# The order of the first loads of a gated cross-attention and mixture-of-experts kernel

## The chip, the cores and the metric

The kernel runs on one core of one Trainium2 chip. The metric is the device time of one launch in microseconds (us); smaller is better. A core has five engines that matter here: TensorE (PE in the profile, with its weight loads listed apart as PEld), VectorE (DVE), ScalarE (ACT), GpSimd (POOL) and SyncE (SP). SP only issues transfers. ACT and POOL can issue transfers too, between their own work. All transfers run on the core's 16 DMA engines.

## The reference

For 16 batch rows of 128 tokens with 256 features (2048 tokens in all), the block computes a gated linear-attention step and then a routed feed-forward step:

```
xn  = layernorm(x)
q   = feature_map(xn @ Wq.T);  gate = sigmoid(xn @ Wg.T + bg)
k,v = split(ctx @ Wkv.T);      k = feature_map(k)        # 16 heads of 16
kv  = sum_s k[s] v[s];  z = 1 / (q . sum_s k[s] + eps)
x   = x + tanh(g_xattn) * ((q @ kv * z) * gate) @ Wo.T
xn2 = layernorm(x)
x   = x + tanh(g_ffn) * (shared(xn2) + sum over 2 of 16 experts, picked by a grouped top-k)
```

`feature_map(t)` is `t + 1` for positive `t` and `exp(t)` otherwise. Each expert is `silu(xn2 @ w1) @ w2` with 176 hidden columns.

## The kernel before

The work is written out by hand, one program for each engine, with semaphores between them. There are three stages.

Stage 1 goes over eight pairs of batch rows (256 tokens each). For each pair, PE projects the context to keys and values (`project`, line 1172), turns the normalised rows (`transpose_first`, line 1163), projects query and gate (`project_q_gate`, line 1224), sums the key-value summary (`summarize`) and applies it (`attend`). ACT evacuates (`front`, line 639, and `back`, line 671), DVE builds the features and masks the summary (`step_of_pair`, line 960), and POOL computes the reciprocal deviations of the layer norms (`norm_scale`, line 488). Pairs 0 and 1 multiply in plain fp32. From pair 2 on, products are made of high and low parts; POOL makes the parts of the weights while pairs 0 and 1 run (`split_weight`, line 516). The routing of stage 2 begins inside stage 1. Stage 2 sends rows to their experts through DRAM, and stage 3 runs 47 expert tiles and adds the results.

The change concerns the very start: what is loaded, on which queue and in what order. SP (lines 389 to 393) and ACT (lines 601 to 608) each issue a list of loads, and each of the two queues is served in the order of issue. Nothing else sets the order. The consumers wait on one semaphore for each load: `s_ctx` (context of pair 0), `s_wkv` (key and value weights), `s_x0` (rows of pair 0), `s_x` (rows of pairs 1 and 2), `s_x_late` (the other rows), `s_wq`, `s_wg`, `s_wo`, `s_gw`, `s_cst` (the table of constants, of which the first 128 columns are the identity matrix used for transposes) and `s_small` (gate bias and two scalars, three small loads that share a count of 48).

PE's program starts with `project(0, True)`, then waits for the constants, then `transpose_first(0)`. The first matmul needs the context and the whole of the key and value weights:

```
for t in range(2):
    for k in range(KC):
        last = mm(ps_kv[:, 512 * t:512 * t + 2 * D], ctx_sb[:, k, t * P:(t + 1) * P], wkv_sb[:, k, :],
```

After `project(0)`, SP issues the context of pair 1 and parts of the expert weights (line 407 on). ACT normalises the rows of pair 0 (`first_norm(0)`), waits for the small loads, takes tanh of the two scalars, waits for two small constants (`s_setup`) and then enters `front(0)`. DVE needs the small loads for half the gate bias (line 1020), which stands ahead of its statistics of pair 1 (line 1022).

Of the kernel before, what the change touches and what calls it, by code (L numbers as in the profile page):

```python
# [26 lines left out]
P = 128  # L27
# [31 lines left out]
def moe_block_kernel(nc, x, ctxT, g_xattn, g_ffn, wqT, wgT, bg, wkvT, woT, gate_wT, w1, w2, sw1, sw2,  # L59
# [33 lines left out]
    with ExitStack() as ctx:  # L93
# [3 lines left out]
        def sem(name):  # L97
            return ctx.enter_context(nc.semaphore(name))
# [180 lines left out]

        s_cst = sem("consts_loaded")  # L280
        s_x0 = sem("x_first_loaded")
        s_x = sem("x_of_pairs_1_and_2_loaded")
        s_x_late = sem("x_rest_loaded")
        s_ctx = sem("ctx_loaded")
        s_wkv = sem("wkv_loaded")
        s_wq = sem("wq_loaded")
# [101 lines left out]
        def _(sp):  # L388
            sp.dma_start(ctx_sb[:, :, :], ctxT_v[:, :, 0:TOK]).then_inc(s_ctx, 16)
            sp.dma_start(wkv_sb[:, :, :], wkvT.rearrange("(k p) n -> p k n", p=P)).then_inc(s_wkv, 16)  # L390
            sp.dma_start(x_all[:, 2:6, :], x_v[:, 2:6, :]).then_inc(s_x, 16)
            sp.dma_start(wg_sb[:, :, :], wgT.rearrange("(k p) n -> p k n", p=P)).then_inc(s_wg, 16)
            sp.dma_start(x_all[:, 6:B, :], x_v[:, 6:B, :]).then_inc(s_x_late, 16)
# [88 lines left out]
        def _(pool):  # L482
            nc.gpsimd.memset(minus_one[:, :], -1.0).then_inc(s_all_sent, 1)
            nc.gpsimd.memset(eps[:, :], LN_EPS)
            nc.gpsimd.memset(minus_half[:, :], -0.5).then_inc(s_half, 1)
            pool.wait_ge(s_half, 1)

# [28 lines left out]
            def split_weight(n):  # L516
                whole, hi, lo, loaded = ((wkv_sb, wkv_hi, wkv_lo, s_wkv), (wq_sb, wq_hi, wq_lo, s_wq),
                                         (wg_sb, wg_hi, wg_lo, s_wg))[n]
                pool.wait_ge(loaded, 16)
                high_part(whole[:, :, :], hi)  # L520
                pool.wait_ge(s_hi, n + 1)
                low_part(whole[:, :, :], hi, lo, s_w_lo)
# [77 lines left out]
        def _(act):  # L600
            act.dma_start(x_all[:, 0:2, :], x_v[:, 0:2, :]).then_inc(s_x0, 16)
            act.dma_start(cst[:, :], consts).then_inc(s_cst, 16)
            act.dma_start(wq_sb[:, :, :], wqT.rearrange("(k p) n -> p k n", p=P)).then_inc(s_wq, 16)
            act.dma_start(bg_sb[:, :], bg).then_inc(s_small, 16)
            act.dma_start(gates[:, 0:1], g_xattn.partition_broadcast(P)).then_inc(s_small, 16)
            act.dma_start(gates[:, 1:2], g_ffn.partition_broadcast(P)).then_inc(s_small, 16)
            act.dma_start(wo_sb[:, :, :], woT.rearrange("(k p) n -> p k n", p=P)).then_inc(s_wo, 16)
# [26 lines left out]
            nc.scalar.activation(tg[:, :], gates[:, :], ACT.Tanh).then_inc(s_tanh, 1)  # L634
            act.wait_ge(s_setup, 2)

            kv_v = ps_kv[:, :].rearrange("p (t n) -> p t n", t=2)
# [48 lines left out]

            front(0, True, False)
            back(0, True)
            first_norm(1)
# [470 lines left out]
        def _(pe):  # L1160
# [11 lines left out]
            def project(i, first):  # L1172

                pe.wait_ge(s_ctx, 16 * (i + 1))
                if not first:
                    pe.wait_ge(s_sk, i)
                for t in range(2):
                    for k in range(KC):
                        last = mm(ps_kv[:, 512 * t:512 * t + 2 * D], ctx_sb[:, k, t * P:(t + 1) * P], wkv_sb[:, k, :],  # L1179
                                  start=(k == 0), stop=(k == KC - 1))  # L1180
                last.then_inc(s_kv_ps, 1)
# [96 lines left out]

            pe.wait_ge(s_wkv, 16)
            def logits(j):  # L1280
# [24 lines left out]
            project(0, True)  # L1305
            pe.wait_ge(s_cst, 16)
            transpose_first(0)
# [233 lines left out]
```

## Time and profile before

| what | value |
|---|---|
| median of 3 runs | 250.24 us (250.19 to 252.75) |
| profiled execution | 251.37 us |
| its span | 249.5 us |
| granted TensorE clock, mean over the span | 0.969 |
| PE busy | 219.7 us (88%) |
| DVE, ACT, POOL busy | 144.4, 109.2, 128.0 us |
| moved by DMA | 35.44 MB, mean 142 GB/s |

The span is the time between the first and the last instruction of the profiled execution; 1.9 us of its 251.37 us lie outside. Times in rows are in us from the start of the span. A load's landing is the moment when its semaphore is complete; the DMA view gives the time from issue to landing. "Lxxx" is a line of the kernel.

### The profile page before, as it was taken

The page shows a single profiled execution, that of the slowest core. Times are in us where ns is not written, and L with a number is a line of the kernel's source. Part 1 is how long each engine was busy: PE and PEld are TensorE (multiplying, and loading weights), DVE is VectorE, ACT ScalarE, POOL GpSimd, SP SyncE. Part 2 cuts the span into 40 slices and gives each one's busy share as a digit, 9 for nine tenths or more (in the row PEclk, how much of TensorE's full clock was granted, in tenths as well). Part 3 has the DMA queues.
Part 4 walks back from the last instruction along what each step waited for, and adds up shares of the span by engine and source line. Part 5 has one row for each costly group of instructions (what it writes and reads, how often), then busy time and mean ns, then how long its engine had stood idle before and what let it go on. Part 6 is the DMA issues. An engine that isn't in the chain of part 4 may idle for free.

```text
span 249.5 us, 4940 instructions
## 1 busy us (share of the span) xinstructions
PE 219.7 (88%) x1332; PEld 186.0 (75%) x1333; DVE 144.4 (58%) x427; ACT 109.2 (44%) x243; POOL 128.0 (51%) x169
## 2 busy tenths in 40 slices
PE   0688999999979897999999989999999999999700
PEld 0265889898959795875766879999998999899500
DVE  1145455455958688666886945454544444454693
ACT  0353648475648381716773543333333333333000
POOL 0865072525343682826677884755455445545610
PEclk9999999999999999799999999999999999999955
DMA  6793505041322092102133787866544433114998
GB/s 204 249 322 89 156 6 159 17 143 45 115 80 78 16 270 99 64 24 84 42 107 125 224 217 217 238 193 172 180 127 117 136 108 105 53 51 131 330 294 296
DMA packets 33566, 35.44 MB, mean 142 GB/s; under 512 B 4566, under 2 KB 31112, under 8 KB 33547
## 3 DMA queue, kind: packets, MB, share of 16 engines
q1 hardware_dynamic: 26912, 24.58, 34.3%
q0 software_dynamic: 3792, 8.43, 9.5%
q10 hardware_dynamic: 2843, 2.19, 2.9%
q8 instruction: 10, 0.16, 0.3%
q14 instruction: 9, 0.07, 0.1%
HBM read 22.41 MB, written 14.73 MB: 149 GB/s over the span
## 4 chain that ended last, share of the span: by engine, by line
PE 62%; DVE 14%; POOL 6%; issue 6%; DMA 6%; ACT 3%; SPq 2%; DVEq 0%; ACTq 0%; POOLq 0%
PE ps_nd L1415 11%; PE ps_o L1433 8%; PE ps_g L1433 8%; PE ps_kv L1424 4%; PE ps_kv L1179 4%; PE ps_o L1242 4%; DMA wkv_sb<-in_wkvT 3%; POOL sent_rows L556 3%; DVE x_all L1156 3%; PE ps_kv L1190 2%; PE ps_t L1405 2%; PE ps_q L1202 2%; PE ps_q L1405 2%; DVE stats L803 2%; PE ps_g L1202 2%
## 5 line engine op out<-in xcount | busy, mean ns | idle before, releaser
L589 POOL DMA_INDIRECT expert_out<-y_sb,xg x47 | 46.7, 993 | 38.1 <-DVE y_sb L1133 36.2
L556 POOL DMA_INDIRECT sent_rows<-pay,slot_u x28 | 32.2, 1149 | 12.4 <-issue 6.5
L1415 PE MATMUL ps_nd<-w_sb,xnT 128*128 (+1 forms) x188 | 35.8, 313 | 0.7 <-ACT xnT L776 0.7
L1125 DVE COPY xn<-ps_kv 88x256 f32<-88x256 f32 x47 | 19.8, 420 | 23.9 <-PE ps_kv L1424 23.9
L1415 PEld LDWEIGHTS ps_nd<-w_sb,xnT 128*128 128x128 f32 x188 | 28.2, 190 | 1.0 <-ACT early L723 0.9
L1433 PE MATMUL ps_o<-w_sb,xn 88*128 (+1 forms) x96 | 24.8, 381 | 0.0
L1433 PE MATMUL ps_g<-w_sb,xn 88*128 (+1 forms) x92 | 23.7, 379 | 0.0
L514 POOL TENSOR_TENSOR ctx_lo<-ctx_sb,ctx_hi 128x512 fp32r<-128x512 f32 x6 | 8.3, 1390 | 25.9 <-ACT ctx_hi L621 25.9
L783 ACT ACTIVATE h_sb<-ps_nd 128x176 f32<-128x176 f32 x47 | 14.9, 318 | 12.6 <-PE ps_nd L1415 12.6
L1133 DVE TENSOR_SCALAR y_sb<-ps_o,xg 128x256 f32<-128x256 f32 x24 | 11.6, 484 | 12.1 <-PE ps_o L1433 12.1
L819 DVE SCALAR_TENSOR_TENSOR kv_space<-kv_space 128x512 f32<-128x512 f32 x8 | 6.3, 789 | 21.2 <-ACT kv_space L654 21.2
L776 ACT COPY xnT<-ps_q 128x256 f32<-128x256 f32 x24 | 8.9, 372 | 21.6 <-PE ps_q L1405 21.6
L1424 PE MATMUL ps_kv<-cst,h_sb 128*88 128x128 f32 x94 | 17.9, 273 | 0.0
L776 ACT COPY xnT<-ps_t 128x256 f32<-128x256 f32 x23 | 8.6, 374 | 21.2 <-PE ps_t L1405 21.2
L614 ACT ACTIVATE pay<-x_all,shift,rstd (+1 forms) x16 | 8.8, 594 | 20.7 <-POOL shift L498 20.7
L1133 DVE TENSOR_SCALAR y_sb<-ps_g,xg 128x256 f32<-128x256 f32 x23 | 11.1, 484 | 11.4 <-PE ps_g L1433 11.4
L1433 PEld LDWEIGHTS ps_o<-w_sb,xn 88*128 88x128 f32 x96 | 16.3, 190 | 1.7 <-issue 0.4
L1433 PEld LDWEIGHTS ps_g<-w_sb,xn 88*128 88x128 f32 x92 | 15.6, 190 | 1.2
L1179 PE MATMUL ps_kv<-wkv_sb,ctx_sb 128*128 128x512 f32 x16 | 9.1, 724 | 8.3 <-DMA wkv_sb<-in_wkvT 8.3
L493 POOL TENSOR_TENSOR less_mean<-mv,minus_one 128x2 f32<-128x2 f32 x16 | 3.2, 198 | 25.9 <-DVE mv L808 24.8
L1242 PE MATMUL ps_o<-wo_sb,q_space 128*128 128x256 f32 x64 | 15.6, 387 | 0.0
L1363 PE MATMUL ps_nd<-w_sb,kv_space 88*128 88x256 f32 x64 | 14.6, 380 | 0.0
(181 smaller groups left out, 510.8 us busy)
## 6 DMA issues: line engine op xcount, KB each, us to landing
xg<-sent_rows SPq DMA_DIRECT2D x47, 129.0 KB, 2.3
w_sb<-in_w SPq DMA_DIRECT2D x32, 176.0 KB
early<-expert_out SPq DMA_DIRECT2D x16, 256.0 KB, 6.4
ctx_sb<-in_ctxT SPq DMA_DIRECT2D x8, 256.0 KB, 2.8
out_x<-x_all SPq DMA_DIRECT2D x8, 256.0 KB, 3.0
sent_rows<-pad_row SPq DMA_DIRECT2D x12, 129.0 KB, 2.7
early<-in_x SPq DMA_DIRECT2D x1, 1280.0 KB, 15.8
expert_out<-y_sb,xg POOLq DMA_INDIRECT x47, 2.8
```

The lines of the kernel that those rows point to most:

```text
L556: pool.indirect_dma_start(sent_rows, bass.IndirectOffsetOnAxis(ap=slot_u[:, k, b:b + 1], axis=0), row, None).then_inc(s_sent[k][chunk], 16)
L589: pool.indirect_dma_start(expert_out, bass.IndirectOffsetOnAxis(ap=xg[:, t % RING, D:D + 1].bitcast(U32), axis=0), y_sb[:, t % YRING, :], ...
L776: nc.scalar.copy(xgT[:, u % 2, :], ps_xT[u % 2]).then_inc(s_xT, 1)
L783: nc.scalar.activation(h_sb[:, u % 2, :], ps_h[u % 2], ACT.Silu).then_inc(s_h, 1)
L1125: V.tensor_copy(hT[:, u % 2, :], ps_hT[u % 2]).then_inc(s_hT, 1)
L1133: V.tensor_scalar(y_sb[:, y_slot, :], ps_y[u % 2], xg[:, slot, D + 1:D + 2], None, ALU.mult).then_inc(s_y, 1)
L1179: last = mm(ps_kv[:, 512 * t:512 * t + 2 * D], ctx_sb[:, k, t * P:(t + 1) * P], wkv_sb[:, k, :], start=(k == 0), stop=(k == KC - 1))
L1242: last = mm(ps_o[:, t * D:(t + 1) * D], aT[:, k, t * P:(t + 1) * P], wo_sb[:, k, :], start=(k == 0), stop=(k == KC - 1))
L1363: last = mm(ps_down[h][:, t * D:(t + 1) * D], hsT[:, g % 2, n, rows], w2_sb[:, at:at + D], start=(n == 0), stop=(n == 1))
L1415: last = mm(ps_h[u % 2], xgT[:, u % 2, k * P:(k + 1) * P], w1_sb[:, bass.ds(e * (KC * HID) + k * HID, HID)], start=(k == 0), stop=(k == KC ...
L1424: last = nc.tensor.transpose(ps_hT[u % 2][:, h * P:(h + 1) * P], h_sb[:, u % 2, h * HH:(h + 1) * HH], ident)
L1433: last = mm(ps_y[u % 2], hT[:, u % 2, h * P:(h + 1) * P], w2_sb[:, bass.ds(e * (2 * D) + h * D, D)], start=(h == 0), stop=(h == 1))
```

## The change

The key and value weights are loaded in two halves, the first 128 input features on SP's queue behind the context, the others on ACT's queue behind the rows of pair 0, each with its own semaphore. PE takes the products of pair 0 by half (both token tiles with half 0, then both with half 1) and waits for each half on its own. The identity is loaded apart from the other constants. Query weights move from ACT's queue to SP's, gate weights from SP's to ACT's, and the rest of the constants from ACT's to SP's. The three small loads are issued by POOL. ACT's wait for the two small constants moves from ahead of `front(0)` to behind it.

```
         @block.sync
             sp.dma_start(ctx_sb[:, :, :], ctxT_v[:, :, 0:TOK]).then_inc(s_ctx, 16)
-            sp.dma_start(wkv_sb[:, :, :], wkvT.rearrange("(k p) n -> p k n", p=P)).then_inc(s_wkv, 16)
+            sp.dma_start(wkv_sb[:, 0, :], wkvT[0:P, :]).then_inc(s_wkv[0], 16)
+            sp.dma_start(wq_sb[:, :, :], wqT.rearrange("(k p) n -> p k n", p=P)).then_inc(s_wq, 16)
+            sp.dma_start(cst[:, P:], consts[:, P:]).then_inc(s_cst, 16)
             sp.dma_start(x_all[:, 2:6, :], x_v[:, 2:6, :]).then_inc(s_x, 16)
-            sp.dma_start(wg_sb[:, :, :], wgT.rearrange("(k p) n -> p k n", p=P)).then_inc(s_wg, 16)
             sp.dma_start(x_all[:, 6:B, :], x_v[:, 6:B, :]).then_inc(s_x_late, 16)
...
             nc.gpsimd.memset(minus_half[:, :], -0.5).then_inc(s_half, 1)
+            pool.dma_start(bg_sb[:, :], bg).then_inc(s_small, 16)
+            pool.dma_start(gates[:, 0:1], g_xattn.partition_broadcast(P)).then_inc(s_small, 16)
+            pool.dma_start(gates[:, 1:2], g_ffn.partition_broadcast(P)).then_inc(s_small, 16)
             pool.wait_ge(s_half, 1)
...
-                pool.wait_ge(loaded, 16)
+                for loaded in parts:
+                    pool.wait_ge(loaded, 16)
...
         @block.scalar
             act.dma_start(x_all[:, 0:2, :], x_v[:, 0:2, :]).then_inc(s_x0, 16)
-            act.dma_start(cst[:, :], consts).then_inc(s_cst, 16)
-            act.dma_start(wq_sb[:, :, :], wqT.rearrange("(k p) n -> p k n", p=P)).then_inc(s_wq, 16)
-            act.dma_start(bg_sb[:, :], bg).then_inc(s_small, 16)
-            act.dma_start(gates[:, 0:1], g_xattn.partition_broadcast(P)).then_inc(s_small, 16)
-            act.dma_start(gates[:, 1:2], g_ffn.partition_broadcast(P)).then_inc(s_small, 16)
+            act.dma_start(wkv_sb[:, 1, :], wkvT[P:2 * P, :]).then_inc(s_wkv[1], 16)
+            act.dma_start(cst[:, 0:P], consts[:, 0:P]).then_inc(s_ident, 16)
+            act.dma_start(wg_sb[:, :, :], wgT.rearrange("(k p) n -> p k n", p=P)).then_inc(s_wg, 16)
             act.dma_start(wo_sb[:, :, :], woT.rearrange("(k p) n -> p k n", p=P)).then_inc(s_wo, 16)
             act.dma_start(gw_sb[:, :, :], gate_wT.rearrange("(k p) n -> p k n", p=P)).then_inc(s_gw, 16)
...
-            act.wait_ge(s_setup, 2)
...
             front(0, True, False)
+            act.wait_ge(s_setup, 2)
             back(0, True)
...
-                for t in range(2):
-                    for k in range(KC):
+                for k in range(KC):
+                    if first:
+                        pe.wait_ge(s_wkv[k], 16)
+                    for t in range(2):
                         last = mm(ps_kv[:, 512 * t:512 * t + 2 * D], ctx_sb[:, k, t * P:(t + 1) * P], wkv_sb[:, k, :],
...
-            pe.wait_ge(s_wkv, 16)
...
             project(0, True)
-            pe.wait_ge(s_cst, 16)
+            pe.wait_ge(s_ident, 16)
             transpose_first(0)
```

On SP at the start of the program, before (`early` holds the rows x):

```order
L389 DMA ctx_sb<-in_ctxT 128x2x256
L390 DMA wkv_sb<-in_wkvT 128x2x512
L391 DMA early<-in_x 128x4x256
L392 DMA wg_sb<-in_wgT 128x2x256
L393 DMA early<-in_x 128x10x256
```

and now:

```order
L390 DMA ctx_sb<-in_ctxT 128x2x256
L391 DMA wkv_sb<-in_wkvT 128x512
L392 DMA wq_sb<-in_wqT 128x2x256
L393 DMA cst<-in_consts 128x574
L394 DMA early<-in_x 128x4x256
L395 DMA early<-in_x 128x10x256
```

The rows of pairs 1 and 2 (128x4x256) now stand fifth on SP's queue instead of third; half of the key and value weights stands where the whole stood.

On POOL at the start of the program, before:

```order
L485 MEMSET minus_half 128x2
L493 ISA
L493 TENSOR_TENSOR less_mean<-mv,minus_one 128x2 [waits ln1_aggr,minus_half_set]
L494 TENSOR_TENSOR var<-mv,eps 128x2
L496 TENSOR_TENSOR rstd<-var,minus_half 128x2 [waits ln1_var]
L498 TENSOR_TENSOR shift<-less_mean,rstd 128x2 [waits rstd1_ready]
L511 TENSOR_TENSOR wkv_hi<-wkv_sb,cst 128x1024 [waits wkv_loaded,consts_loaded]
```

and now:

```order
L487 MEMSET minus_half 128x2
L488 DMA bg_sb<-in_bg 128x2
L489 DMA gates<-in_g_xattn 128x1
L490 DMA gates<-in_g_ffn 128x1
L498 ISA
L498 TENSOR_TENSOR less_mean<-mv,minus_one 128x2 [waits ln1_aggr,minus_half_set]
L499 TENSOR_TENSOR var<-mv,eps 128x2
L501 TENSOR_TENSOR rstd<-var,minus_half 128x2 [waits ln1_var]
L503 TENSOR_TENSOR shift<-less_mean,rstd 128x2 [waits rstd1_ready]
L516 TENSOR_TENSOR wkv_hi<-wkv_sb,cst 128x1024 [waits wkv_loaded_1,wkv_loaded_0,consts_loaded]
```

Three DMA issues now stand ahead of the first layer norm's scale on POOL, which ACT's `first_norm(0)` and then PE's first transposes wait for.

On PE at the start of the program, before:

```order
L1179 MATMUL ps_kv<-wkv_sb,ctx_sb 128x512 [waits ctx_loaded,wkv_loaded]
L1179 MATMUL ps_kv<-wkv_sb,ctx_sb 128x512 x3
L1168 MATMUL ps_t<-cst,xn 128x128 [waits xn_ready,consts_loaded]
L1168 MATMUL ps_t<-cst,xn 128x128 x3
L1234 MATMUL ps_q<-xnT,wq_sb 128x256 [waits xnT_ready,wg_loaded,wq_loaded]
```

and now:

```order
L1184 MATMUL ps_kv<-wkv_sb,ctx_sb 128x512 [waits wkv_loaded_0,ctx_loaded]
L1184 MATMUL ps_kv<-wkv_sb,ctx_sb 128x512
L1184 MATMUL ps_kv<-wkv_sb,ctx_sb 128x512 [waits wkv_loaded_1]
L1184 MATMUL ps_kv<-wkv_sb,ctx_sb 128x512
L1171 MATMUL ps_t<-cst,xn 128x128 [waits xn_ready,identity_loaded]
L1171 MATMUL ps_t<-cst,xn 128x128 x3
L1239 MATMUL ps_q<-xnT,wq_sb 128x256 [waits xnT_ready,wg_loaded,wq_loaded]
```

The first matmul now waits for the context and half 0 alone; half 1 is waited for two matmuls later, and the transposes wait for the identity instead of the whole table.

## Rows read from the trace of the kernel before

**Rows 1.** The page: the span.
```profile
span 249.5 us, 4940 instructions
```

**Rows 2.** Chain of waits, start to 60 us: start, length, what the chain was in.
```profile
0.72 0.46 SPq L389
...
1.23 7.06 DMA wkv_sb<-in_wkvT
...
8.33 5.52 PE ps_kv L1179 x8
13.85 0.45 PE ps_t L1168 x4
...
14.39 0.59 ACT xnT L646
...
18.24 0.98 DVE q_space L826
...
19.91 0.74 DVE sk_space L837
...
22.38 3.44 PE ps_kv L1179 x8
```

**Rows 3.** DMA view, issues in 1 to 14 us: queue, KB, us to landing.
```profile
early<-in_x SPq DMA_DIRECT2D x1, 512.0 KB, 10.4
cst<-in_consts ACTq DMA_DIRECT2D x1, 351.0 KB, 6.2
...
ctx_sb<-in_ctxT SPq DMA_DIRECT2D x1, 256.0 KB, 3.9
```

**Rows 4.** Windows: length, busy time of PE to POOL, PEclk, DMA share, GB/s.
```profile
2.00:4.00 2.00, 0.00 (x0) 0.00 (x0) 0.00 (x0) 0.00 (x0) 0.00 (x0) 1.00 0.84 236
4.00:6.00 2.00, 0.00 (x0) 0.00 (x0) 1.06 (x6) 0.00 (x0) 0.00 (x0) 1.00 0.98 347
6.00:8.00 2.00, 0.00 (x0) 0.00 (x0) 0.53 (x6) 1.48 (x2) 1.26 (x4) 1.00 1.06 367
8.00:10.00 2.00, 1.67 (x2) 0.84 (x3) 0.70 (x6) 0.90 (x2) 1.58 (x1) 1.00 0.61 170
```

**Rows 5.** Timeline: start, length, engine, line, operation, and the wait before it.
```profile
1.27 0.48 ACTq L602 DMA_DIRECT2D cst<-in_consts  x1
1.75 0.46 SPq L391 DMA_DIRECT2D early<-in_x  x1
...
6.10 0.19 POOL L493 TENSOR_TENSOR less_mean<-mv,minus_one 128x2 f32<-128x2 f32 x1 [5.22 <-DVE mv L808]
...
7.81 1.09 ACT L614 ACTIVATE xn<-early,shift,rstd 128x256 f32<-128x256 f32 x2
...
10.39 2.35 POOL L514 TENSOR_TENSOR wkv_lo<-wkv_sb,wkv_hi 128x1024 fp32r<-128x1024 f32 x1
11.06 0.34 PEld L1179 LDWEIGHTS ps_kv<-wkv_sb,ctx_sb 128*128 128x128 f32 x1 [0.52 <-issue]
11.91 0.25 PEld L1179 LDWEIGHTS ps_kv<-wkv_sb,ctx_sb 128*128 128x128 f32 x1 [0.52 <-issue]
...
13.42 0.20 ACT L634 ACTIVATE tg<-gates 128x2 f32<-128x2 f32 x1 [4.52 <-DMA gates<-in_g_ffn]
...
14.05 0.39 SPq L410 DMA_DIRECT2D ctx_sb<-in_ctxT  x1
...
14.44 0.12 DVE L1027 TENSOR_SCALAR half_tg<-tg 128x1 f32<-128x1 f32 x1
...
16.07 1.46 DVE L819 SCALAR_TENSOR_TENSOR kv_space<-kv_space 128x512 f32<-128x512 f32 x1 [1.51 <-ACT kv_space L654]
```

**Rows 6.** Timeline of POOL: its first DMA issue, and the longest of 32.
```profile
87.13 1.19 POOL L556 DMA_INDIRECT sent_rows<-pay,slot_u  x1 [0.18 <-issue]
...
140.72 4.37 POOL L556 DMA_INDIRECT sent_rows<-pay,slot_u  x1 [0.30 <-issue]
```

**Rows 7.** DMA view, issues in 14 to 15 us: the context of pair 1.
```profile
ctx_sb<-in_ctxT SPq DMA_DIRECT2D x1, 256.0 KB, 5.9
```

More of the change, by code:

```diff
@@ L280, in moe_block_kernel @@
         s_cst = sem("consts_loaded")
+        s_ident = sem("identity_loaded")
         s_x0 = sem("x_first_loaded")
@@ L284, in moe_block_kernel @@
         s_ctx = sem("ctx_loaded")
-        s_wkv = sem("wkv_loaded")
+        s_wkv = [sem(f"wkv_loaded_{k}") for k in range(KC)]
         s_wq = sem("wq_loaded")
@@ L516, in split_weight @@
             def split_weight(n):
-                whole, hi, lo, loaded = ((wkv_sb, wkv_hi, wkv_lo, s_wkv), (wq_sb, wq_hi, wq_lo, s_wq),
-                                         (wg_sb, wg_hi, wg_lo, s_wg))[n]
-                pool.wait_ge(loaded, 16)
+                whole, hi, lo, parts = ((wkv_sb, wkv_hi, wkv_lo, s_wkv), (wq_sb, wq_hi, wq_lo, [s_wq]),
+                                        (wg_sb, wg_hi, wg_lo, [s_wg]))[n]
+                for loaded in parts:
+                    pool.wait_ge(loaded, 16)
                 high_part(whole[:, :, :], hi)
```

## The prediction

> **What bounds the kernel now.** I read the page first for the span, 249.5 us [rows 1]; the execution's own 251.37 us lie 1.9 above it. The 250.24 median is 1.1 below this execution, so the sum below is made as a difference, against 251.37, and then taken off the median.
>
> Then the chain of waits over the start [rows 2]. It should be read as a relay: SP issues the context (0.72), then the chain sits in the load of the key and value weights from 1.23 to 8.29, then in `project(0)` on PE (8.33 to 13.85), the transposes, the copy of them by ACT (14.39), the query features on DVE (18.24), the masked summary (19.91), and `project(1)` at 22.38. Every piece follows from the one ahead. So PE has nothing to do for 8.33 us, and the last thing missing there is one load. Whatever that load gains, the pieces behind it gain, if no other load or engine takes its place; later stages hang on these pieces by semaphores, not on the clock on the wall.
>
> Third, what else was moved while PE waited. The rates [rows 4] give 0.472 MB by 4.0 us, 1.166 by 6.0, 1.900 by 8.0. PE needed the context and the weights, 0.79 MB, and the rows of pair 0, 0.26 MB. The rest was the table of constants, query weights and rows of pairs 1 and 2, which the two queues put in between. That is the room for this change.
>
> **The change part by part.**
>
> 1. *Weights in halves.* Now 256 KB of context and 256 KB of half 0 stand first on SP's queue, the rows of pair 0 and half 1 on ACT's. With both queues drawing alike, half 0 is through when 4 x 256 KB = 1.049 MB have moved, at 4.0 + (1.049 - 0.472) / 0.347 = 5.66 us [rows 4]. A landing comes later than that. The context landed at 0.72 + 3.9 = 4.62 [rows 2, 3], where 0.524 MB (it and the rows of pair 0) were through at 4.15: 0.5 later. The constants landed at 1.27 + 6.2 = 7.47 [rows 3, 5]; ACT's 607 KB up to there, doubled, is 1.243 MB, through at 6.21: 1.3 later. The weights landed at 8.29; SP's 768 KB doubled is 1.573 MB, through at 7.11: 1.2 later. So half 0 lands between 5.66 + 0.5 = 6.2 and 5.66 + 1.3 = 7.0. I take 6.6, nearer the later rows, since it is second on its queue as they were. PE starts at 6.6 instead of 8.3: **1.7 us** (1.3 to 2.1).
>
> 2. *Order of the products.* The same eight matmul passes, 5.52 us [rows 2]; half 1 is needed after four of them, 4 x 0.85 = 3.4 us later (11.06 to 11.91 is one slow pass [rows 5]), at 10.0, and should land by 7.0. Cost nothing; its cover is 3 us. The passes are slow at first: eight take 3.44 us in `project(1)` [rows 2], so about five of the first eight ran at half pace, though the granted clock reads 1.00 (2.4 GHz) in every window shown [rows 4]. The trace does not show how long the slow stretch lasts from another start. Bounds: none slow, 3.44 (2.1 gained), or all eight, 6.8 (1.3 lost). I take 5.52 again, as PE is as idle ahead of it as before, and keep both ends.
>
> 3. *Identity apart.* 576 KB on ACT's queue, doubled 1.18 MB, by the same reckoning in at 7.4. The transposes come at 6.6 + 5.52 = 12.1. Nothing; cover 4.7.
>
> 4. *Rest of the constants, rows of pairs 1 and 2, later.* The constants are now behind 768 KB on SP, 1055 KB with them. Before, 768 KB were in at 8.29 and 1280 KB (the rows of pairs 1 and 2) at 1.75 + 10.4 = 12.15 [rows 3, 5]; between these, 10.5. POOL then splits the weights, which took until 12.74, 4.45 us from the landing [rows 5]: now until 14.9, and 1.4 more for the scale of pair 1, 16.3. DVE waits for that ahead of the masked summary, at 19.91 - 1.7 = 18.2: cover 1.9. The rows of pairs 1 and 2 stand at 1567 KB; on the same line 14.3, though that line contains the slow stretch 8 to 10 us [rows 4]. From there to the end of half_tg takes 1.1 (13.42 to 14.56 [rows 5]), so DVE could begin the key features at 15.4 instead of 16.07 - 1.7 = 14.4, and end them 1.46 later at 16.9, against 16.5 for the query features. Cost 0 to 0.4; I take 0, since that line is the slow case.
>
> 5. *Small loads on POOL.* Three issues stand ahead of the first scale, which now starts at 6.10 [rows 5]. POOL's first issue took 1.19 us, 0.30 apart [rows 6]: 3 x 1.5 from 0.9 is 5.4, cover 0.7. Behind that there is more: the rows of pair 0 are normalised at 8.90 [rows 5] and PE needs them at 12.1, 3.2 us. At the longest row, 4.37 each, POOL is free at 14.9 and the rows come at 17.7, 3.9 late against 13.85. I take 1.5, as three loads of 1 KB or less have little to wait for, and the 4.37 stands alone among 32. The small loads landed last at 13.4 before, when tanh started [rows 5]; even that would leave the copy at 12.6 only 1 us late.
>    The Trainium skill's "GPSIMD Engine Reference", section "Instruction dispatch", says the first call to freshly loaded code on GpSimd costs about 6 us with nothing to see for it. By that rule the estimate is the second rival below. This trace's first issue at 87.13 has 0.18 us ahead of it and no such gap [rows 6].
>
> 6. *ACT and SP.* Two issues fewer on ACT and one more on SP; both lists end well before either engine is needed. Nothing. ACT's wait moved behind `front(0)` was not last before: tanh at 13.42, copy at 14.39. Nothing.
>
> 7. *What is late next.* The context of pair 1 is issued after `project(0)` but queued behind all of SP's loads; it landed at 14.05 + 5.9 = 19.95 [rows 5, 7] and is needed at 22.38 - 1.7 = 20.7. SP's list ahead of it grows by 31 KB, so cover is some 0.6 us. A gain above 2.4 us at this place would need it earlier.
>
> **Sum.** 1.73 at the start, nothing given back: 251.37 - 1.7 = 249.7 for an execution like the profiled one, 250.24 - 1.7 = **248.5** for the median. Its own range, from term 1 and the 0.4 of term 4, is 248.1 to 249.4.
>
> **The rivals.**
>
> - *The small loads get in the way.* While ACT's queue handled its three small loads the rate fell to 170 GB/s [rows 4]; now they run beside the weights. From 4.0 us the missing 0.577 MB would take 3.4 us at 170 instead of 1.7 at 347: half 0 at 7.4 + 1 = 8.4, no gain, 250.2. Against it: the fall came long after these loads were issued, and the trace does not say whose fault it was. A chance of 0.20.
> - *A gap on POOL's first issue.* 6 us more, and POOL is free at 11.4, the rows of pair 0 are normalised 2.8 later at 14.2, the transposes 0.35 later than before: 250.6. This is the Trainium skill's rule of term 5. Chance 0.06.
> - *PE runs fast from sooner on.* Up to 2.1 us of term 2 on top, held by term 7 near 2.4 in all unless that load is earlier too: 246.4 to 247.7. Nothing in the rows speaks for it but the unknown; 0.12.
> - *POOL's issues are slow, and the kernel is slower.* The point from which it decides is 3.4 us from issue to issue: then POOL is free at 11.1 and the rows of pair 0 come at 13.9, as late as the transposes were before. At 4.37 each, 0.30 apart, it is 250.24 + 3.9 = 254.1. One row in 32 speaks for it. Chance 0.07.
>
> The forecast keeps 0.55.
>
> **How the numbers follow.** A measurement of this kernel can tell about 1% (2.5 us) from no change. Faster by over 1% (under 247.7): most of the third rival and the far end of the forecast, 0.19. Slower by over 1%: the last rival, 0.07. The rest, 0.74, is within 1%. The range takes the forecast, the first two rivals and the near part of the third: 247.0 to 250.8, with about 0.18 outside.
>
> **What would show it.** PE's first matmul near 6.6 us, waiting for half 0, and no gap between the second and third pass pairs; transposes near 12.1 straight behind; `project(1)` near 20.7 without a wait for the context. A first matmul at 8 us or later means the loads weren't freed; one at 6.6 with transposes that wait for the normalised rows means POOL; the rate in 4 to 8 us tells of the small loads. The prediction is wrong if PE's start gains and `project(1)` does not.

## The result and the profile after

The changed kernel takes **254.70 us** (median of four executions, 254.32 to 256.78), the kernel before 250.22 (four executions beside them). The ratio is 1.018, with an interval of 1.010 to 1.025: it is slower, by about 4.5 us, where the forecast was 248.5 with a range to 250.8. The profiled execution took 254.75 us, with a span of 252.8 against 249.5 before [rows 1].

I read the start on PE first, since the change is there. This is the timeline of PE (start, length, engine, line, operation, and in brackets the idle time before it with what ended it):

```profile
6.10 5.24 PE L1184 MATMUL ps_kv<-wkv_sb,ctx_sb 128*128 128x512 f32 x8 [6.10 <-DMA wkv_sb<-in_wkvT]
...
12.91 1.97 PE L1239 MATMUL ps_q<-xnT,wq_sb 128*128 128x256 f32 x8 [1.14 <-DMA wg_sb<-in_wgT]
...
19.41 2.06 PE L1258 MATMUL ps_kv<-v_sb,kv_space 128*128 128x136 f32 x8 [2.80 <-issue]
22.47 2.15 PE L1270 MATMUL ps_nd<-sk_space,q_space 128*128 128x136 f32 x8 [1.01 <-DVE sk_space L840]
...
25.27 4.13 PE L1184 MATMUL ps_kv<-wkv_sb,ctx_sb 128*128 128x512 f32 x8
```

PE begins 2.2 us sooner than before (6.10 against 8.33 [rows 2]) and is still ahead at the query products, 12.91 against 15.12. Then it stands still for 2.80 us ahead of `summarize(0)`, and `project(1)` begins at 25.27. The timeline of the kernel before has it at 22.22 (22.38 in the chain of rows 2):

```profile
22.22 3.60 PE L1179 MATMUL ps_kv<-wkv_sb,ctx_sb 128*128 128x512 f32 x8
```

"issue" as the cause of the 2.80 us says only that the profile saw no releaser; what PE needs there is the key features (`kv_space`) from DVE. So the next view is DVE, in the same columns:

```profile
12.36 0.23 DVE L1008 CAST ones_b<-cst 128x128 bf16<-128x128 f32 x1 [6.33 <-DMA cst<-in_consts]
12.51 1.92 DVE L1009 CAST tri_b<-cst 128x128 bf16<-128x128 f32 x1
...
14.50 2.39 DVE L1013 COPY head_mask<-cst 128x128 f32<-128x128 f32 x1
...
17.44 0.17 DVE L1023 TENSOR_SCALAR half_bg<-bg_sb 128x2 f32<-128x2 f32 x1
...
18.61 0.69 DVE L822 SCALAR_TENSOR_TENSOR kv_space<-kv_space 128x512 f32<-128x512 f32 x1
```

DVE's list of small copies starts when the constants land, at 12.36, and ends with half_bg at 17.6: 5.2 us. `tri_b` and `head_mask` took 1.92 and 2.39 us; in the kernel before the same two took 0.22 each, and POOL's first pass of the split began only behind them:

```profile
7.62 0.22 DVE L1006 CAST tri_b<-cst 128x128 bf16<-128x128 f32 x1
...
7.91 0.22 DVE L1010 COPY head_mask<-cst 128x128 f32<-128x128 f32 x1
...
8.42 1.89 POOL L511 TENSOR_TENSOR wkv_hi<-wkv_sb,cst 128x1024 fp32r<-128x1024 f32 x1 [0.91 <-DMA wkv_sb<-in_wkvT]
```

The reason for the lengths in the changed kernel stands on its POOL:

```profile
1.35 0.74 POOL L488 DMA_DIRECT2D bg_sb<-in_bg  x1 [0.46 <-issue]
...
6.12 0.20 POOL L498 TENSOR_TENSOR less_mean<-mv,minus_one 128x2 f32<-128x2 f32 x1 [2.93 <-DVE mv L811]
...
12.41 1.93 POOL L516 TENSOR_TENSOR wkv_hi<-wkv_sb,cst 128x1024 fp32r<-128x1024 f32 x1 [4.86 <-DMA cst<-in_consts]
14.42 2.38 POOL L519 TENSOR_TENSOR wkv_lo<-wkv_sb,wkv_hi 128x1024 fp32r<-128x1024 f32 x1
```

POOL's split of the key and value weights waits for the constants too, so both engines were released by one landing, and each of the two long copies ends when a pass of POOL ends (14.43 beside 14.34, 16.89 beside 16.80). ACT is behind it:

```profile
11.80 0.20 ACT L638 ACTIVATE tg<-gates 128x2 f32<-128x2 f32 x1 [3.13 <-DMA gates<-in_g_ffn]
...
17.64 0.60 ACT L678 ACTIVATE q_space<-ps_q 128x512 f32<-128x512 f32 x1 [3.69 <-DVE half_bg L1023]
```

Why the constants were so late is told by the DMA view (destination and source, queue, KB, us from issue to landing) and the windows (length; busy time of PE, PEld, DVE, ACT, POOL with their instructions; granted clock of PE; DMA share; GB/s):

```profile
early<-in_x SPq DMA_DIRECT2D x1, 512.0 KB, 12.2
cst<-in_consts SPq DMA_DIRECT2D x1, 287.0 KB, 10.1
...
gates<-in_g_xattn POOLq DMA_DIRECT2D x1, 0.5 KB, 7.1
gates<-in_g_ffn POOLq DMA_DIRECT2D x1, 0.5 KB, 9.1
```

```profile
6.00:8.00 2.00, 1.90 (x3) 0.90 (x4) 0.03 (x2) 0.42 (x1) 1.27 (x4) 1.00 0.59 170
8.00:10.00 2.00, 2.00 (x5) 0.91 (x4) 0.00 (x0) 0.67 (x2) 0.00 (x0) 1.00 0.53 180
...
18.00:20.00 2.00, 0.59 (x3) 0.62 (x4) 1.93 (x7) 1.45 (x4) 1.34 (x2) 0.88 0.83 156
20.00:22.00 2.00, 1.46 (x7) 1.14 (x6) 0.97 (x3) 0.89 (x2) 1.88 (x3) 0.50 0.15 46
22.00:24.00 2.00, 1.53 (x7) 1.56 (x8) 0.48 (x3) 0.20 (x1) 1.84 (x5) 0.50 0.62 180
24.00:26.00 2.00, 2.00 (x8) 1.61 (x8) 1.20 (x4) 0.43 (x1) 1.84 (x4) 0.50 0.00 0
```

The fall of the rate that the kernel before has at 8 to 12 us (170 GB/s [rows 4], then 210) now lies at 6 to 10 us, when the constants are under way. And after PE's pause the granted clock is 0.50 (1.2 GHz instead of 2.4) for some 6 us: the summary takes 2.06 us and the attention 2.15 where before they took 1.09 and 1.16.

One sum holds for all kernels of this study: the profiled execution's time less the start of `project(1)` in the timeline is 227.7 to 229.5 us in all sixteen (229.2 before, 229.5 after). So what was lost or won lies ahead of `project(1)`, to within the 1.8 us between these sums.

### The profile page after: what moved, and what is told of

It reads as the page before. It is cut to its first block, busy times and chain, and to the rows that moved or that the text cites. A ratio compares the mean times of both kernels' runs of the same rounds, so it can differ in the third digit from the quotient of the medians.

```text
span 252.8 us, 4942 instructions
## 1 busy us (share of the span) xinstructions
PE 222.5 (88%) x1332; PEld 188.2 (74%) x1333; DVE 147.1 (58%) x427; ACT 109.1 (43%) x243; POOL 130.6 (52%) x172
## 3 DMA queue, kind: packets, MB, share of 16 engines
q10 hardware_dynamic: 2555, 2.15, 2.7%
## 4 chain that ended last, share of the span: by engine, by line
PE 69%; DVE 13%; issue 5%; DMA 4%; POOL 3%; ACT 2%; ACTq 1%; DVEq 0%; POOLq 0%
PE ps_nd L1419 11%; PE ps_o L1437 8%; PE ps_g L1437 8%; PE ps_nd L1367 6%; DMA wg_sb<-in_wgT 4%; PE ps_kv L1428 4%; PE ps_o L1247 4%; DVE x_all L1159 3%; PE ps_kv L1354 3%; PE ps_kv L1258 2%; PE ps_kv L1195 2%; PE ps_q L1409 2%; PE ps_nd L1270 2%; PE ps_t L1409 2%; PE ps_q L1207 2%
## 5 line engine op out<-in xcount | busy, mean ns | idle before, releaser
L786 ACT ACTIVATE h_sb<-ps_nd 128x176 f32<-128x176 f32 x47 | 14.9, 317 | 12.6 <-PE ps_nd L1419 12.6
L1136 DVE TENSOR_SCALAR y_sb<-ps_o,xg 128x256 f32<-128x256 f32 x24 | 11.6, 484 | 12.1 <-PE ps_o L1437 12.1
L822 DVE SCALAR_TENSOR_TENSOR kv_space<-kv_space 128x512 f32<-128x512 f32 x8 | 5.5, 693 | 20.6 <-ACT kv_space L656 20.6
```

The lines of the kernel that those rows point to most:

```text
L786: nc.scalar.activation(h_sb[:, u % 2, :], ps_h[u % 2], ACT.Silu).then_inc(s_h, 1)
L1136: V.tensor_scalar(y_sb[:, y_slot, :], ps_y[u % 2], xg[:, slot, D + 1:D + 2], None, ALU.mult).then_inc(s_y, 1)
```

## The experiments

The theory: the loss comes from one place. The constants, put fourth on SP's queue and slowed by the fall in the rate, release DVE's copies and POOL's split together; DVE waits for POOL, half_bg and the key features come late, PE stops, and its clock drops. The rivals: the lateness of the loads alone; the halves and the new order of the products; POOL's issues (these the profile itself answers: POOL's first scale began at 6.12, as before). Each group below takes one link. "Start" is that of `project(1)` in the timeline, 22.22 before and 25.27 after.

### What makes the rate fall

**Gates set in place.**

```
-            pool.dma_start(gates[:, 0:1], g_xattn.partition_broadcast(P)).then_inc(s_small, 16)
-            pool.dma_start(gates[:, 1:2], g_ffn.partition_broadcast(P)).then_inc(s_small, 16)
+            nc.gpsimd.memset(gates[:, 0:2], 1.0).then_inc(s_gset, 1)
```

> The changed kernel without the two broadcast loads of the gate scalars: GpSimd sets them to 1.0, so the output has other gate factors. Theory (the broadcast loads slow every load beside them: 170 and 180 GB/s between 6 and 10 us): with them gone the rate stays near 340 GB/s, the constants land near 9.5, the rows of pairs 1 and 2 near 11.5, the key features at 14, no half clock: 248 to 249 us. Rival (the rate falls for another reason, such as the order of large loads): the dip stays, constants near 12.3, 254.7 us.

Measured: 248.64 us, ratio 0.989 (0.983 to 0.995). The rate was 364 and 369 GB/s in the two windows, the constants landed 6.3 us after their issue instead of 10.1, the late rows of x 12.1 instead of 16.0; start 20.27. So the two loads of half a KB each cause the fall.

**The same pieces from different addresses.**

```
+            pool.dma_start(gates[:, 0:1], consts[:, 0:1], allow_slow_non_contiguous=True).then_inc(s_small, 16)
+            pool.dma_start(gates[:, 1:2], consts[:, 1:2], allow_slow_non_contiguous=True).then_inc(s_small, 16)
```

> The two broadcast loads, which read one 4-byte number 128 times, are replaced by loads of one column of the constants table each: again 128 pieces of 4 bytes, but from 128 different addresses; all else is the changed kernel (the gate factors are other numbers, so the output is not the reference's). If the fall in the DMA rate comes from 128 reads of one address, it goes away: over 340 GB/s from 6 to 10 us, the constants' rest lands near 8.5 us, the time is near that of the kernel with the gates set in place, 248.6. If it comes from the many tiny pieces, or from the place in the queues, the fall stays: near 170 to 180 GB/s from 6 to 10 us, constants at about 12, and the time is near that of the changed kernel, 254.7.

Measured: 248.91 us, ratio 0.991 (0.988 to 0.995), start 20.99. Windows, and the DMA view of those loads:

```profile
6.00:8.00 2.00, 1.80 (x2) 0.84 (x3) 0.09 (x3) 0.36 (x1) 1.26 (x4) 1.00 1.01 341
8.00:10.00 2.00, 2.00 (x4) 0.93 (x3) 0.77 (x2) 0.82 (x3) 0.72 (x1) 1.00 1.10 369
```

```profile
gates<-in_consts POOLq DMA_DIRECT2D x2, 0.5 KB, 5.7
```

As many pieces of 4 bytes on the same queue, but no fall. What is left as its cause is 128 reads of one address.

**The same in the kernel before** (on ACT's queue, where it has these loads):

> The kernel before with its two broadcast loads replaced by loads of one column of the constants table each (128 different addresses; the output has other gate factors). If 128 reads of one address make the fall in the rate, it goes away here too (8 to 12 us: over 330 GB/s instead of 170 and 210), the small loads land near 9 to 10 instead of 13.4, so ACT's copy goes with the transposes' end. The constants and weights landed ahead of the fall in the kernel before, so little hung on it: the copy of the transposes comes 0 to 0.5 us earlier (14.39 before), but wg lands earlier (14.55 before), half_bg near 9: 249.5 to 251, and the changed kernel's loss was then a fall moved onto loads that something waits for. If the fall was costing this kernel as well: under 249.

Measured: 250.53 us, ratio 0.998 (0.996 to 1.001), start 21.80. In its windows the fall is gone there too:

```profile
8.00:10.00 2.00, 2.00 (x3) 0.90 (x4) 2.00 (x4) 0.48 (x1) 1.92 (x2) 1.00 1.15 330
10.00:12.00 2.00, 2.00 (x3) 0.67 (x2) 1.84 (x3) 0.20 (x1) 2.00 (x1) 1.00 1.15 331
```

So the kernel before had the fall and hardly paid for it: what it waited for had landed already. The change put the fall and the constants into the same four microseconds.

### Which part of the change costs

**Constants third, ahead of the query weights.**

```
+            sp.dma_start(cst[:, P:], consts[:, P:]).then_inc(s_cst, 16)
             sp.dma_start(wq_sb[:, :, :], wqT.rearrange("(k p) n -> p k n", p=P)).then_inc(s_wq, 16)
-            sp.dma_start(cst[:, P:], consts[:, P:]).then_inc(s_cst, 16)
```

> The changed kernel with one swap on SP: the rest of the constants third, the query weights fourth. Theory (late constants: they land at 12.31, VectorE's constant copies then overlap with GpSimd's weight split and stretch from 0.9 to 4.8 us, the key features come 2.5 us late, PE idles 2.8 us and falls to half clock): the constants land near 9.6, the copies end by 15, the key features wait for the rows of pairs 1 and 2 (14.9) and come at 16.1, PE's gap shrinks from 2.8 to under 1 us, the clock stays at 2.4 GHz: 254.7 - 2.5 - 2.9 = 249.3 us. Rival (ScalarE's wait for the half bias behind front(0) is what stops it, whatever the order of the loads): 254 us. Rival (query weights, now fourth, come at 12.3 and stop PE): project_q_gate not before 12.4, no loss, since it begins at 12.9 now.

Measured: 249.88 us, ratio 0.997 (0.992 to 1.001), start 20.58. The rate still falls (167, 209 GB/s), but the constants land 7.2 us after their issue. In DVE's timeline the copies still wait for POOL, only early enough:

```profile
9.11 1.92 DVE L1009 CAST tri_b<-cst 128x128 bf16<-128x128 f32 x1
...
11.10 2.38 DVE L1013 COPY head_mask<-cst 128x128 f32<-128x128 f32 x1
...
14.03 0.16 DVE L1023 TENSOR_SCALAR half_bg<-bg_sb 128x2 f32<-128x2 f32 x1
```

Swapping two lines puts the time about 5 us under the changed kernel's (0.997 against 1.018 of the kernel before).

**The halves alone**, put into the kernel before: half 0 on SP, half 1 on ACT behind the rows of pair 0, products by half; everything else as before.

> The kernel before with one part of the change alone: the key and value weights in two halves, half 0 on SP's queue and half 1 on ACT's behind the rows of pair 0, and the products in the order of the halves. Constants in one piece third on ACT's queue, the small loads behind them on ACT's queue, ACT's wait for the setup where it was. My theory (late constants are what loses the time): PE starts near 6.1 us as in the changed kernel; the constants land near 9, so the copies of DVE stand beside the split of the weights less than in the changed kernel; ACT's wait ahead of the first rows lets the transposes' copy go at about 13.7 as before, so that most of the start's gain is lost there: 249 to 250.5. The rival (halves and the new order of products themselves cost what was lost, as PE's clock has more pauses): 252 or more, with windows at a granted clock of 0.50 between 18 and 28 us.

Measured: 250.76 us, ratio 1.001 (0.997 to 1.004), start 22.27. PE began at 5.94, 2.4 us sooner than before, and nothing of it arrived. ACT's timeline shows where it stopped:

```profile
13.74 0.20 ACT L636 ACTIVATE tg<-gates 128x2 f32<-128x2 f32 x1 [5.03 <-DMA gates<-in_g_ffn]
13.95 0.59 ACT L648 COPY xnT<-ps_t 128x512 f32<-128x512 f32 x1
```

The transposes were done near 11.9; their copy stood behind the tanh, which waits for the small loads. The rival that blames the halves falls: they cost nothing, but alone they give nothing. DVE's two long copies stood beside the split here too (1.92 and 2.38 us), at no cost, as half_bg had to wait for the small loads until 13.7 in any case.

### Lateness, or the collision on DVE

**POOL's split held back until DVE's list is through.**

```
             pool.wait_ge(s_cst, 16)
+            pool.wait_ge(s_setup, 2)
             split_weight(0)
```

> The changed kernel with GpSimd's first weight split held back until VectorE has made the small constants. Theory (the two engines slow each other): VectorE's copies and fills take 1.3 us instead of 5.1, half_bg comes at 13.7 instead of 17.4, key features at 16.1 behind the rows of pairs 1 and 2; the split ends at 18.0, so the scale of pair 1 comes at 19.4 and with it the masked summary, 2.2 us sooner than 21.6: 251 to 252 us. Rival (VectorE is slow by itself at that time): copies still 5 us, and later, as the split adds its 4.3: 256 us or more.

Measured: 252.27 us, ratio 1.005 (1.001 to 1.009), start 24.18. DVE's timeline:

```profile
12.50 0.22 DVE L1010 CAST tri_b<-cst 128x128 bf16<-128x128 f32 x1
...
16.43 2.29 DVE L823 SCALAR_TENSOR_TENSOR kv_space<-kv_space 128x512 f32<-128x512 f32 x1
```

The copies fell back to 0.22, so POOL had held them. But now the key features met the split's second pass (2.29 instead of 0.69), the shift of pair 1 stood behind the split until 20.4, and the clock read 0.50 from 22 to 26 us all the same, in the profiled execution, whose 253.30 is the slowest of ten. A part came back, and the wait moved.

**The two long copies done by ACT.**

```
             front(0, True, False)
+            act.wait_ge(s_cst, 16)
+            nc.scalar.copy(tri_b[:, :], const("tri")).then_inc(s_masks, 1)
+            nc.scalar.copy(head_mask[:, 0:P], const("head_mask")).then_inc(s_masks, 1)
             act.wait_ge(s_setup, 2)
```

> The changed kernel with two of DVE's copies of constants (the cast of tri and the first part of head_mask, the two that took 1.92 and 2.39 us) done by ACT behind the third copy of front(0); all loads as in the changed kernel, so constants and rows of pairs 1 and 2 land as late (about 12.3 and 14.9 us). My theory (the late constants cost by the two copies that wait for POOL's split of the weights): DVE is through with its list by 13.7 instead of 17.5, ACT's exponentials start near 14.6 instead of 17.6, the key features follow the rows of pair 1 near 16.2, the masked summary is near 19 or sooner, the granted clock stays at 1.00 from 18 to 28 us: 249.5 to 251.5. If the late loads alone cost what was lost, or if POOL's split then holds the key features instead (two inputs of 128x512): 252 to 254.7.

Measured: 254.10 us, ratio 1.013 (1.009 to 1.017), start 22.57. My expectation for DVE was wrong, as its timeline shows:

```profile
11.94 1.94 DVE L1014 COPY group_mask<-cst 128x16 f32<-128x16 f32 x2
...
13.95 2.34 DVE L1019 TENSOR_SCALAR dest<-cst 128x32 f32<-128x32 f32 x1
```

The wait is not tied to those copies: whichever copy or scaling of DVE came next while a pass of POOL ran waited to its end, here two that take 0.2 us else, and half_bg was there only at 16.8. The times fall apart, one execution at 250.5 (the profiled one, clock 1.00 from 18 to 28 us) and four at 253.0 to 254.8. The four have a mean granted clock of 0.956 to 0.967 against 0.977, as the changed kernel has (0.957 to 0.967), but no trace of them exists: that the clock drops in some executions of this kernel and not in others is likely, not shown.

**The split moved behind the scales of pairs 1 and 2**, all loads as late as in the changed kernel:

```
             first_rstd(0)
             pool.wait_ge(s_cst, 16)
-            split_weight(0)
             first_rstd(1)
-            split_weight(1)
             first_rstd(2)
+            split_weight(0)
+            split_weight(1)
             split_weight(2)
```

> The changed kernel with POOL's split of the key and value weights moved behind the scales of pairs 1 and 2 (the split weights are first used near 37 us, and POOL stood idle from 27 to 35); all loads as in the changed kernel, so constants and rows of pairs 1 and 2 still land near 12.3 and 14.9 us. If it is the collision of DVE's copies with the split that costs: the copies take 0.22 us each, half_bg is ready at 13.6 instead of 17.4, the key features start near 16.2 instead of 18.6, the masked summary is near 18 to 18.5, the granted clock stays at 1.00, project(1) starts near 20.2 instead of 25.5: 249 to 250.5. If the lateness of the loads itself costs it: the summary is no sooner than 20, 252 to 254.7. If the split, run later, holds the features or sums of pair 1 on DVE for 2 us and more: 251 to 253.

Measured: **249.09 us**, ratio 0.994 (0.991 to 0.997), start 20.68. DVE's timeline:

```profile
12.45 0.22 DVE L1009 CAST tri_b<-cst 128x128 bf16<-128x128 f32 x1
...
13.51 0.16 DVE L1023 TENSOR_SCALAR half_bg<-bg_sb 128x2 f32<-128x2 f32 x1
14.78 0.75 DVE L806 BATCH_NORM_STATS2 stats<-early 128x6 f32<-128x256 f32 x2 [1.10 <-DMA early<-in_x]
...
15.89 0.69 DVE L822 SCALAR_TENSOR_TENSOR kv_space<-kv_space 128x512 f32<-128x512 f32 x1
```

This decides it. The rate still falls (204 and 182 GB/s), constants and rows of x are as late (10.1 and 12.0 us after their issue), and the loss is gone: 5.6 us come back. Lateness by itself cost little: DVE stood 1.10 us for the rows of pairs 1 and 2, and the time is within 0.5 us of the kernels whose loads come early (248.64 to 248.91). The collision by itself cost no more. With the constants third, the gates set in place and the halves alone, the two copies took 1.92 and 2.38 us as well, and none of these kernels is slower than the kernel before. The loss needs both: DVE's list starts late, and the collision makes it nearly 4 us longer.

### How much of it is PE's clock

**Three matmuls on old data in PE's pause**, between `project_q_gate(0)` and `summarize(0)`; everything else is the changed kernel.

```
+            for n in range(3):
+                mm(ps_o[:, :], wkv_sb[:, n % 2, 0:P], wkv_sb[:, n % 2, :], start=True, stop=True)
             pe.wait_ge(s_vones, 1)
             summarize(0)
```

> The changed kernel with three matmuls added behind the gate projection of pair 0, into a bank that nobody reads (2.6 us of work in a gap of 2.8 us). Theory (the idle gap brings PE to half clock from about 19.7 to 25.8 us, which costs 2.9 us): no half clock there, summarize 1.1 instead of 2.1 us, attend 1.2 instead of 2.15, project(1) 3.44 instead of 3.92: 251.8 us. Rival (the fall comes anyway, or costs nothing in the end since another engine waits): 254.7 us.

Measured: 252.09 us, ratio 1.003 (1.000 to 1.006), start 22.62. Timeline of PE, and its windows:

```profile
16.48 2.74 PE L1316 MATMUL ps_o<-wkv_sb 128*128 128x512 f32 x6
19.06 1.09 PE L1258 MATMUL ps_kv<-v_sb,kv_space 128*128 128x136 f32 x8
```

```profile
20.00:22.00 2.00, 0.97 (x9) 0.85 (x8) 0.88 (x3) 1.09 (x2) 1.90 (x3) 1.00 0.35 83
22.00:24.00 2.00, 2.00 (x11) 1.28 (x11) 1.30 (x4) 0.58 (x1) 1.84 (x6) 1.00 0.45 138
```

With the pause filled the clock stays at 1.00, and 2.6 us come back in the medians. The start in this profile is 2.65 sooner, but not all of that is the clock: here the constants landed 0.8 us sooner than in the profile of the changed kernel, half_bg stands at 16.66 instead of 17.44, and `summarize(0)` began 0.35 sooner. The pieces of PE that ran at half clock differ by 2.5 us in all: the summary took 1.09 instead of 2.06, the attention 1.17 instead of 2.15, `project(1)` 3.60 instead of 4.13. So of the 5.6 us that the split moved later gives back, about 2.5 are the half clock that followed the pause, and about 3 are left for the pause and the wait themselves. By the ratios (1.018, 1.003, 0.994) the parts would be 3.8 and 2.2, so this division is good to about 1 us.

The length of the pause does not settle whether the clock falls. In the profile of the halves alone PE stood still for 2.77 us, and the clock stayed at 1.00:

```profile
14.68 1.96 PE L1238 MATMUL ps_q<-xnT,wq_sb 128*128 128x256 f32 x8 [2.77 <-ACT xnT L648]
```

```profile
14.00:16.00 2.00, 1.32 (x6) 1.23 (x7) 1.22 (x6) 2.00 (x4) 1.00 (x3) 1.00 1.12 362
```

With the split held back it fell after pauses of 1.53 and 1.40 us. What sets these cases apart no run here shows.

### Versions that keep the gain

**Gates loaded as one number each and spread by a matmul** (and the tanh moved behind the first pair's `back`):

```
+            pool.dma_start(g_row[0:1, 0:1], g_xattn.partition_broadcast(1)).then_inc(s_small, 16)
+            pool.dma_start(g_row[0:1, 1:2], g_ffn.partition_broadcast(1)).then_inc(s_small, 16)
...
+            mm(ps_o[:, 0:2], const("ones")[0:1, :], g_row[0:1, :], start=True, stop=True).then_inc(s_spread, 1)
```

> The changed kernel with the two gates loaded as one number each (4 bytes, one piece instead of 128) and spread over the partitions by a matmul with a row of ones; the tanh moved behind the rest of the first pair, where the spread numbers are there. The output is the reference's. If the 128-piece broadcasts cause the fall in the rate, this is like the kernel with the gates set in place: 364 to 369 GB/s from 6 to 10 us, the constants' rest at 8.5, 248 to 249.5. If the fall is caused by other loads that stand beside them (bias, identity), it is like the changed kernel: 252 to 255.

Measured: 248.86 us, ratio 0.993 (0.988 to 0.997), start 20.16; 353 and 376 GB/s. As with the gates set in place, now with nothing left out.

**That and five matmuls on zeros before the weights land.**

```
+            nc.vector.memset(y_sb[:, 0, :], 0.0).then_inc(s_zero, 1)
...
+            for n in range(5):
+                mm(ps_o[:, 0:D], y_sb[:, 0, 0:P], y_sb[:, 0, :], start=True, stop=True)
             project(0, True)
```

> The kernel with the gates spread by a matmul, and five matmuls of 256 columns on zeros before the first product, while PE waits for the weights (about 1.3 to 5 us); their output is overwritten. If the first passes are slow because PE was idle ahead of them, project(0) falls from 5.2 to 6.1 us to about 3.5 to 4 and all that follows comes 1.5 to 2.5 us earlier, if the constants and the rows of pairs 1 and 2 let it: 246 to 247.5. If the first passes are slow for another reason, or the key features then wait for loads, no change against the kernel with the gates spread: 248 to 249.5.

Measured: 250.25 us, ratio 0.997 (0.993 to 1.000), start 20.06: no gain. PE's timeline:

```profile
6.03 3.79 PE L1188 MATMUL ps_kv<-wkv_sb,ctx_sb 128*128 128x512 f32 x8 [0.22 <-DMA wkv_sb<-in_wkvT]
...
16.06 1.17 PE L1262 MATMUL ps_kv<-v_sb,kv_space 128*128 128x136 f32 x8 [1.04 <-issue]
```

`project(0)` fell from 5.21 to 3.79 us, so its first passes are slow because PE comes to them idle; the 1.4 us then went into new pauses, since half_bg came at 14.1 as ever, out of a list of DVE that began at 9.05 and still met the split.

**Three mends in one** (gates spread, constants third, the two copies on ACT):

> Three mends in one: gates loaded as one number each and spread by a matmul, the constants' rest third on SP's queue (ahead of the query weights), and the two copies by ACT. Against the kernel with the gates spread alone (248.86): the query exponentials start with the query products' end near 14 as there, half_bg near 10.5 instead of 14; the rows of pair 1 are normalised sooner, so the masked summary comes near 16.5 to 17 instead of 17.9 and project(1) near 19.2: 247.3 to 248.3 if that gain stays; 248.9 if project(1) then waits for its context or the query weights are now late.

Measured: 248.22 us, ratio 0.990 (0.986 to 0.994); start 21.39 in the profiled execution, whose 250.67 is the slowest of seven. half_bg came at 12.6, not at the 10.5 that I expected, as group_mask and dest took 1.94 and 2.32 us beside the split. Not to be told from the 248.86 of the gates alone.

**The same with the five matmuls:**

> The same with the five matmuls on zeros ahead of project(0). The kernel with these alone had project(0) shorter by 1.4 us (3.79 against 5.21), but its summary came no sooner (16.06 against 16.52), as the query exponentials waited for half_bg until 14.1. With half_bg near 10.5 they start near 13 and the summary near 15; project(1) then comes near 18 if the rows of pair 1 (landing near 11.5) and its context (landing near 18) are there: 246 to 247.5. If the shift of pair 1 on POOL or the context of pair 1 holds it: 247.5 to 249.

Measured: **247.11 us** (246.62 to 248.26), ratio 0.985 (0.982 to 0.989), the fastest of the study: 3.7 us under the kernel before, measured beside it, and faster than the changed kernel by 7.6. PE's timeline:

```profile
1.18 4.63 PE L1318 MATMUL ps_o<-y_sb 128*128 128x256 f32 x10 [1.18 <-DVE y_sb L1006]
6.18 3.67 PE L1191 MATMUL ps_kv<-wkv_sb,ctx_sb 128*128 128x512 f32 x8 [0.37 <-DMA wkv_sb<-in_wkvT]
...
18.62 3.60 PE L1191 MATMUL ps_kv<-wkv_sb,ctx_sb 128*128 128x512 f32 x8
```

**The same with the split later in place of the copies on ACT:**

> The kernel with gates spread by a matmul and five matmuls on zeros, with the constants' rest third on SP's queue and POOL's split moved as in the other run, the copies back on DVE. Against the kernel with the copies on ACT (247.11): half_bg near 9 instead of 12.5, so the query exponentials start with the end of the query products, near 13; the key features start near 13.5 as there, held by the rows of pair 1 or ACT; the shift of pair 1 near 14 instead of 16; the masked summary near 15.7 instead of 16.3: 246 to 247.2. If the split then holds a feature product of pair 1 on DVE: 247 to 248.

Measured: 247.63 us, ratio 0.988 (0.983 to 0.993), start 18.41. half_bg was there at 9.1, as expected, but the mask only at 16.10 (15.7 expected), behind PE's summary. The intervals overlap (0.983 to 0.993 and 0.982 to 0.989), so these two versions can't be told apart.

## Why the prediction was wrong

- **Term 1, right in kind, a little small.** Half 0 let PE begin at 6.10; forecast 6.6, and just outside the bounds 6.2 to 7.0. The gain at PE's start was 2.2 us, not 1.7.
- **Term 2, right.** `project(0)` took 5.24 us against 5.52; with this start and no work ahead it took 5.2 to 6.5 in the profiles of this study, and 3.7 to 3.8 with work ahead of it. Both lie inside the bounds 3.44 and 6.8. The third rival (fast from sooner on) did not happen by itself.
- **Term 3, harmless.** The identity landed at 1.79 + 7.3 = 9.1, not 7.4, still ahead of the transposes at 11.18.
- **Term 4, the step that failed.** It priced the later constants at 0 to 0.4 us and took 0. Their landing was forecast at 10.5, without bounds, and came at 12.3; the rows of pairs 1 and 2 came at 14.9 instead of 14.3. POOL's split took as long from there as reckoned and ended at 16.8 instead of 14.9. What I left out is DVE's list of copies: the same landing releases it, and I had no term for it. In the kernel before it ran from 7.48, with all the long copies done when POOL's first pass began at 8.42. Now it took 5.2 us, the key features ended at 19.3 instead of 16.9, and PE's pause of 2.8 us was followed by the half clock, which the sum had no term for either. With the split moved later, the same late landing let the key features end at 16.6 (15.89 + 0.69): the missing cost is the list beside the split, not the landing alone.
- **Term 5, right in sign.** The three issues took 0.74, 0.58 and 0.56 us and ended at 3.2, not 5.4; the first scale began at 6.12, as before (6.10 [rows 5]). The rival that ended slower by POOL's issues did not come, nor did a gap at the first of them: 0.46 us lie ahead of it. The second rival had taken its 6 us from the Trainium skill's "GPSIMD Engine Reference", section "Instruction dispatch", which states about that for the first call to a freshly loaded kernel on GpSimd. The last small load was there at 11.7, sooner than the 13.4 I allowed.
- **Term 6, wrong though its sum looked right.** That ACT's wait was not last held for the kernel before. With PE sooner it is among the last: the halves alone lost their whole gain to the small loads, which landed at 13.7 and which both the tanh and, through half_bg, this wait need. Moving the wait, with the small loads there at 11.7, let the copies go at 11.91. It put the same wait ahead of the query exponentials, where ACT stood for 3.69 us.
- **Term 7, right.** Nothing waited for the context of pair 1.
- **The first rival** named the right cause, the small loads, and the wrong victim. I priced the fall against the weights, at 4 to 8 us; they were through when it came, and it struck the constants. The last sentence of the prediction was the one that came true: PE's start gained and `project(1)` did not.

With the collision taken out and all else left, the changed kernel takes 249.09 against 251.05 measured beside it: 2.0 us less (0.7 to 2.3 by the interval of the ratio), about what term 1 had promised, with `project(1)` 1.5 us sooner. That supports the mechanism of the gain, though the kernel before was not run with its split moved, and its own products stood beside passes of POOL too (1.46 us for the key features [rows 5]). The sum lacked a cost larger than the gain, about 3 us of waiting and 2.5 us of half clock.

The Trainium skill's "SBUF — State Buffer", section "Who interferes with whom", says that DVE and GpSimd share one pair of ports, that whichever issues first holds it for its whole instruction, that copies, casts and scalings of DVE can be of the kind that needs it, and that an instruction of DVE with two inputs in SBUF contends with one of GpSimd that reads SBUF. The runs agree: 1.92, 1.94, 2.29, 2.34 and 2.39 us where the same instructions take 0.2 to 0.7 alone, each held until a pass of POOL had ended. They agree the other way round as well: beside the key features (18.61 to 19.30) POOL's `less_mean` took 0.74 us instead of 0.20.

## What to carry to other kernels

When a load is moved back, list every engine that its landing releases, not only the one on the path, and ask which of them will now run at the same time: two that never met may do so. Before counting a load as harmless, ask what else is in flight when it lands; a fall in the DMA rate that cost nothing in one order can cost microseconds in the next. A pause of PE should be priced with what the clock did after pauses in the traces at hand, not with its length alone; where they show both outcomes, as here 0.50 after 2.80 us and 1.00 after 2.77, the price is a range.

## What the runs showed of the hardware

- Two loads that read one 4-byte number 128 times each held all queues together to 166 to 210 GB/s for some 4 us; loads of the same size from 128 addresses left 330 to 369 GB/s. It was so on POOL's queue and on ACT's. Why one address is slow for the others is not shown.
- A copy, cast or scaling of DVE, or a product of two inputs in SBUF, waited for a pass of POOL that was under way, however small it was: 128x32 numbers took 2.34 us. A scaling that reads what PE wrote (`ps_nd`) did not: 0.19 us at 24.74 in the changed kernel, inside POOL's pass from 24.65 to 25.69.
- PE's first eight passes took 5.2 to 6.5 us after idling and 3.67 to 3.79 behind five matmuls on zeros, although the granted clock reads 1.00 in all those windows.
